# A two-layer graph network on eight cores: split products for the first pair, the attention mask added in the VectorE maximum, and new orders

## What was changed

The first pair's h is split into high and low parts like the others (`FULL = 0`), and its products with W and with the score columns are split products; the last pair reuses the first pair's buffers. The mask is no longer a product: VectorE adds it while it takes the maximum, one instruction for each head, with a sign turned (`scale=-1.0` in the exponential). `w_heads` is loaded in four loads of one head, and the second pair's x is loaded ahead of it. The bias b2 of the last pair is one bfloat16 product of three parts in place of two float32 products. All engines' orders, the PSUM banks and the fillers are new.

```diff
-FULL = 1
+FULL = 0
...
-        ht_hi, ht_lo = ([None] * FULL + [sb(f"{name}{k}", [P, C, 2 * P], F32R) for k in range(FULL, PAIRS)] for name in ("ht_hi", "ht_lo"))
+        ht_hi, ht_lo = ([sb(f"{name}{k}", [P, C, 2 * P], F32R) for k in range(PAIRS - 1)] for name in ("ht_hi", "ht_lo"))
+        ht_hi, ht_lo = ht_hi + ht_hi[:1], ht_lo + ht_lo[:1]
...
-            load_x(pair(0)); load_a_rows(); load_heads(0); load_heads(1); load_x(pair(1)); load_adj(); load_x(pair(2)); load_out(); load_x(pair(3))
+            load_x(pair(0)); load_a_rows(); load_x(pair(1)); load_head(0); load_head(1); load_head(2); load_head(3); load_adj(); load_x(pair(2))
...
             def soft_max(p, b):
 
+                if p.is_first() and b == 0:
+                    dve.wait_ge(mask_ready, 1)
                 wait(dve, "scores_leaky", p, b + 1)
-                dve.tensor_reduce(zm[p.k][:, b, :], zt[:, b, :, :], X, ALU.max, negate=True).then_inc(S["scores_max"], 1)
+                for hd in range(H):
+                    last = dve.tensor_tensor_reduce(zt[:, b, hd, :], zt[:, b, hd, :], mask[:, :], -1.0, 3.0e38, ALU.add, ALU.min, zm[p.k][:, b, hd:hd + 1])
+                last.then_inc(S["scores_max"], 1)
...
-                    act.activation(zp[:, b, hd, :], zt[:, b, hd, :], ACT.Exp, bias=zm[p.k][:, b, hd:hd + 1],
+                    act.activation(zp[:, b, hd, :], zt[:, b, hd, :], ACT.Exp, bias=zm[p.k][:, b, hd:hd + 1], scale=-1.0,
...
             def ht_high(p):
 
                 wait(act, "ht_done", p)
+                if p.is_last():
+                    wait(act, "wv_done", p, lag=PAIRS - 1)
+                    wait(act, "rows_done", p, lag=PAIRS - 1)
...
-                mm(bank.rearrange("p (h m) -> p h m", h=H), ident_bf[:, :], mask_bf[:, :].unsqueeze(1).broadcast_to([P, H, P]), True, False)
-                mm(bank.rearrange("p (h m) -> p h m", h=H), parts, rowsel[:, 0:H, :], False, False)
+                mm(bank.rearrange("p (h m) -> p h m", h=H), parts, rowsel[:, 0:H, :], True, False)
...
-                mm(both[:, part(s), :], ident_bf[:, :], mask_bf[:, :].unsqueeze(1).broadcast_to([P, len(graphs), P]), True, False)
...
                 if p.is_last():
-                    pe.wait_ge(const_rows_in, 16)
-                    for b in range(2):
-                        mm(ps[:, FFN_BANK[p.k][0], b * F:(b + 1) * F], ident[:, :], b2_bc, False, False)
+                    pe.wait_ge(b2_split, 5)
+                    mm(ps[:, FFN_BANK[p.k][0], :].rearrange("p (b o) -> p b o", b=2), rowsel[:, 0, :], b2_parts[:, :].unsqueeze(1).broadcast_to([P, 2, F]), False, False)
```

The first steps of VectorE's order and of TensorE's, before and after; in TensorE's last steps (not shown) the order before has eleven fillers in nine places between pair 3's second-layer products and the last gathers and one behind them, the new order one in all:

```diff
-            selectors(); norm1_stats(pair(0)); norm1_var(pair(0)); a_rows_split(); head_scores(0); head_scores(1); norm1_stats(pair(1))
-            norm1_stats(pair(2)); norm1_var(pair(1)); norm1_var(pair(2)); head_scores(2); head_scores(3); heads_low(0); ht_low(pair(1)); adj_cast()
+            selectors(); norm1_stats(pair(0)); a_rows_split(); norm1_var(pair(0)); norm1_stats(pair(1)); norm1_var(pair(1)); head_scores(0)
+            head_scores(1); heads_low(0); ht_low(pair(0)); head_scores(2); head_scores(3); wa_split(); ht_low(pair(1)); heads_low(1)
+            norm1_stats(pair(2)); f_rows_split(pair(0)); norm1_var(pair(2)); adj_cast(); wv_odd(pair(0), 1); mask_cast(); soft_max(pair(0), 0)
...
-            warm(12, 0); spread(0); warm(2, 1); spread(1); warm(1, 2); h_transposes(pair(0)); spread(2); spread(3); warm(2, 5); wv_unit(pair(0), 0)
-            wv_unit(pair(0), 1); wv_unit(pair(0), 2); wv_unit(pair(0), 3, bank_free=(("wa_ready", 0, 1),))
-            h_transposes(pair(1), bank_free=(("ht_copied", 0, 1),)); score_rows(pair(0), bank_free=(("wa_ready", 0, 2),))
+            warm(7, 0); spread(0); warm(5, 1); spread(1); warm(1, 2); h_transposes(pair(0)); warm(2, 3); spread(2); spread(3); warm(5, 5)
+            h_transposes(pair(1)); warm(5, 6); wv_unit(pair(0), 0); warm(4, 7); score_rows(pair(0))
+            score_rows(pair(1), bank_free=(("wa_ready", 0, 1),)); wv_unit(pair(0), 1, bank_free=(("wa_ready", 0, 2),))
+            wv_unit(pair(0), 2, bank_free=(("ht_lo", 0, 1),)); scores(pair(0), 0, bank_free=(("wa_ready", 0, 3),))
```

More of the change, by code:

```diff
@@ L29 @@
 STEP = 32
-FULL = 1
+FULL = 0
 FULL_OUT = 0
[L35 to L49, removed]
+FFN_BANK = ((7,), (1,), (4,), (1,))
+WV_BANK = ((6, 1, 2, 4,), (5, 7, 1, 6,), (5, 2, 0, 6,), (4, 2, 3, 4,))
+H2_BANK = ((2, 0, 7, 3,), (4, 7, 3, 0,), (2, 6, 7, 5,), (6, 3, 5, 6,))
+H3T_BANK = ((2,), (0,), (0,), (4, 7,))
+HIDDEN_BANK = ((6,), (2,), (6,), (2, 7,))
+HT_BANK = ((2,), (5,), (6,), (4,))
+LAST_BANK = ((1,), (5,), (1,), (5, 4,))
+M_BANK = ((5, 3,), (4, 6,), (3, 2,), (6, 0,))
+OUT_BANK = ((0,), (7,), (3,), (5, 3,))
+PROBS_BANK = ((2, 4,), (2, 5,), (2, 6,), (0, 1,))
+PROBS2_BANK = ((0,), (5,), (4,), (2, 6,))
+ROWS_BANK = ((7,), (0,), (5,), (7,))
+ROWS2_BANK = ((6,), (0,), (4,), (4,))
+SCORES_BANK = ((3, 6,), (3, 4,), (6, 4,), (7, 0,))
+SCORES2_BANK = ((5,), (0,), (3,), (2, 1,))
 A_BANK = (0, 1, 3, 4)
-WH2_BANK = ((0, 7,), (2, 0,), (4, 5,), (2, 5,))
+WH2_BANK = ((1, 5,), (1, 3,), (0, 1,), (0, 7,))
 SPLIT_FROM = {"ht_hi": FULL, "ht_lo": FULL, "heads_hi": FULL_OUT, "heads_lo": FULL_OUT}
@@ L82, in by_chunks, with by_heads @@
     return np.ascontiguousarray(a.reshape((n, P) + a.shape[1:]).swapaxes(0, 1))
-def by_halves(a, axis):
-    return np.ascontiguousarray(np.stack(np.split(a, 2, axis=axis)))
+def by_heads(a):
+    return np.ascontiguousarray(a.transpose(2, 0, 1, 3))
 def laid_out(x, adj, w_heads, a_heads, w_out, a_out, w1, b1, w2, b2, gamma, beta, l1w, l1b):
@@ L141, in build @@
         adj_f = sb("adj_f", [P, P])
-        mask_bf = sb("mask_bf", [P, P], BF16)
+        mask = sb("mask", [P, P], BF16)
         deg = sb("deg", [P, 1])
@@ L218, in build @@
         unused = sb("unused", [P, 2, F], BF16)
+        b2_rest = deg_bias
+        b2_low = unused[:, 1, :]
         a_rows, a_rest = (res[1][0:COLS, 0, k * P:(k + 1) * P] for k in range(2))
@@ L226, in build @@
         cols_landed = sem("cols_landed")
-        heads_in = [sem(f"heads_in{k}") for k in range(2)]
-        a_rows_landed, a_zeroed, a_split, a_spread = sem("a_rows_landed"), sem("a_zeroed"), sem("a_split"), sem("a_spread")
+        heads_in = [sem(f"heads_in{k}") for k in range(H)]
+        b2_split, a_rows_landed, a_zeroed, a_split, a_spread = sem("b2_split"), sem("a_rows_landed"), sem("a_zeroed"), sem("a_split"), sem("a_spread")
         out_in, ffn_in, last_in = sem("out_in"), sem("ffn_in"), sem("last_in")
@@ L354, in load_adj, with load_head @@
                 sp.dma_start(adj_i[:, :, :], adj).then_inc(adj_in, 16)
-            def load_heads(half):
-                sp.dma_start(wh[:, :, 2 * half:2 * half + 2, :], w_heads[half, :, :, :, :]).then_inc(heads_in[half], 16)
+            def load_head(hd):
+                sp.dma_start(wh[:, :, hd, :], w_heads[hd, :, :, :]).then_inc(heads_in[hd], 16)
             def load_out():
@@ L518, in _ @@
[L518 to L525, removed]
+            rstd1(pair(0)); rstd1(pair(1)); rstd1(pair(2)); soft(pair(0), 0); soft(pair(0), 1); out_low(0); rstd1(pair(3)); elu_less(pair(0), 0)
@@ new lines, in _ @@
+            out_low(1); soft(pair(1), 0); out_low(2); h2_low(pair(0), 0); elu_less(pair(0), 1); ffn_low(0); elu_less(pair(0), 2); out_low(3)
+            h2_low(pair(0), 1); soft(pair(1), 1); h2_low(pair(0), 2); elu_less(pair(0), 3); h2_low(pair(0), 3); soft(pair(2), 0); elu_less(pair(1), 0)
+            ffn_low(1); add_beta(pair(0)); soft(pair(2), 1); elu_less(pair(1), 1); elu_less(pair(1), 2); h2_low(pair(1), 0); h2_low(pair(1), 1)
+            soft(pair(3), 0); elu_less(pair(1), 3); h2_low(pair(1), 2); elu_less(pair(2), 0); h2_low(pair(1), 3); out_less(pair(0))
@@ L526, in _ @@
+            rstd2(pair(1)); ov_low(pair(2)); scale2(pair(1)); add_beta(pair(2)); hidden_low(pair(2)); rstd3(pair(1)); rstd2(pair(2))
+            add_bias(pair(1)); scale2(pair(2)); rstd3(pair(2)); add_beta(pair(3)); rstd2(pair(3)); rstd3(pair(3)); add_bias(pair(2))
             add_bias(pair(3))
@@ L550, in mask_cast @@
                 dve.wait_ge(adj_ready, 1)
-                dve.tensor_scalar(mask_bf[:, :], adj_f[:, :], 0.0, NEG, ALU.is_le, ALU.mult).then_inc(mask_ready, 1)
+                dve.tensor_scalar(mask[:, :], adj_f[:, :], 0.0, NEG, ALU.is_le, ALU.mult).then_inc(mask_ready, 1)
             def a_rows_split():
@@ L708, in soft_max2 @@
                 wait_part(dve, "scores2_leaky", p, s)
-                dve.tensor_reduce(ym[p.k][:, part(s)], yt[p.e][:, part(s), :], X, ALU.max, negate=True).then_inc(part_done("scores2_max", s), 1)
+                for b in range(2) if s is None else (s,):
+                    last = dve.tensor_tensor_reduce(yt[p.e][:, b, :], yt[p.e][:, b, :], mask[:, :], -1.0, 3.0e38, ALU.add, ALU.min, ym[p.k][:, b:b + 1])
+                last.then_inc(part_done("scores2_max", s), 1)
             def soft_sum2(p, s=None):
@@ L879, in _ @@
[L879 to L886, removed]
@@ new lines, in _ @@
```

(109 more changed lines are left out.)

144 lines of the change are left out of this document (48 added, 96 removed).

## The program it belongs to

```
h   = relu(layernorm(x))                        # x: 64 graphs x 128 nodes x 256
Wh  = h @ W[head]                               # 4 heads, 256 x 256
e   = leaky(Wh@a1 (column) + Wh@a2 (row))       # 128 x 128 scores
att = softmax(where(adj > 0, e, -1e9))
g   = elu(concat over heads (att @ Wh))         # 128 x 1024
o   = elu(the same layer, one head, W_out 1024 x 256)
y   = relu(o @ w1 + b1) @ w2 + b2 + o
x   = x + layernorm(y)*gamma + beta
h3  = relu(layernorm(x))
out = x + deg*(h3@Wi + b) + adj @ (h3@Wj)
```

## Where the time went without the edit

| | before |
|---|---|
| median of 3 runs | 133.97 us |
| profiled execution | 133.58 us |
| its span on the slowest core | 131.8 us |
| granted TensorE clock | 0.995 to 1.0 on all cores |
| busy: TensorE, VectorE, ScalarE, GpSimd | 94%, 70%, 65%, 65% |
| busy in 20 to 100 us of 80: TensorE, VectorE | 80.0, 56.3 us |

### One profiled run, no edit

The page is one execution under the profiler, slowest core; times in us unless marked ns, Lnnn a source line. Parts: engine busy times, 40 slices in busy tenths (PEclk is TensorE's granted clock), DMA queues, the critical chain, the costliest instruction groups (busy, mean ns, idle before and its releaser), DMA issues. The chain is left out here.

```text
span 131.8 us, 2612 instructions; the slowest of 8 cores (129.6 to 131.8 us)
## 1 busy us (share of the span) xinstructions
PE 124.4 (94%) x816; PEld 100.7 (76%) x816; DVE 92.1 (70%) x279; ACT 85.6 (65%) x218; POOL 85.6 (65%) x118
## 2 busy tenths in 40 slices
PE   4999989999999999999999999999999899999980
PEld 1374437687898999889999899999988677865840
DVE  2657949899829653872473953977889985789790
ACT  7244669999999998688378747559435665241510
POOL 3300720309589989886999879999997895352520
PEclk9999999999999999999999999999999999999997
DMA  3799894000000000000000000000000020000222
GB/s 82 164 295 322 205 325 164 0 5 0 2 0 5 0 0 2 0 5 0 0 0 7 2 0 0 0 5 0 0 0 0 5 80 2 0 0 0 80 79 85
DMA packets 2749, 6.33 MB, mean 48 GB/s; under 512 B 416, under 2 KB 816, under 8 KB 2608
## 3 DMA queue, kind: packets, MB, share of 16 engines
q1 hardware_dynamic: 2736, 6.17, 15.7%
HBM read 5.12 MB, written 1.05 MB: 47 GB/s over the span
## 5 line engine op out<-in xcount | busy, mean ns | idle before, releaser
L448 POOL TENSOR_TENSOR h_lo<-lend,h_hi 128x512 fp32r<-128x512 f32 x16 | 20.5, 1284 | 1.9 <-ACT h_hi L994 1.9
L1155 PE MATMUL ps<-wo_hi,h_hi 128*128 128x256 f32 x64 | 19.5, 304 | 0.0
L1155 PE MATMUL ps<-wo_hi,h_lo 128*128 128x256 f32 x64 | 18.1, 282 | 0.0
L1155 PE MATMUL ps<-wo_lo,h_hi 128*128 128x256 f32 x64 | 18.0, 282 | 0.0
L693 DVE SCALAR_TENSOR_TENSOR lend<-lend,ps 128x512 f32<-128x512 f32 x16 | 10.8, 683 | 9.8 <-POOL lend L455 7.3
L1155 PE MATMUL ps<-at,wv 128*128 128x128 f32 x128 | 17.2, 276 | 0.0
L1155 PEld LDWEIGHTS ps<-at,wv 128*128 128x128 f32 x128 | 15.8, 191 | 0.3 <-issue 0.2
L1138 PE MATMUL ps<-ident_bf 128*128 128x512 bf16 x30 | 11.6, 484 | 1.9 <-POOL ident_bf L402 1.9
L965 ACT ACTIVATE lend<-lend,zm 128x128 f32<-128x128 f32 x32 | 12.4, 397 | 0.1
L1155 PEld LDWEIGHTS ps<-wo_lo,h_hi 128*128 128x128 f32 x64 | 12.2, 191 | 0.0
L1155 PEld LDWEIGHTS ps<-wo_hi,h_hi 128*128 128x128 f32 x64 | 12.2, 190 | 0.0
(11 more groups left out here) (194 smaller groups left out, 355.1 us busy)
## 6 DMA issues: line engine op xcount, KB each, us to landing
xa<-in_all SPq DMA_DIRECT2D x4, 256.0 KB, 8.0
lend<-in_all SPq DMA_DIRECT2D x2, 512.0 KB, 6.9
wo<-in_all SPq DMA_DIRECT2D x1, 1024.0 KB, 12.3
rows_bc<-in_all SPq DMA_DIRECT2D x1, 768.0 KB, 13.0
out<-res SPq DMA_DIRECT2D x3, 256.0 KB, 2.1
l1w_sb<-in_all SPq DMA_DIRECT2D x1, 512.0 KB, 13.4
ffn_sb<-in_all SPq DMA_DIRECT2D x1, 512.0 KB, 14.0
out<-res SPq DMA_DIRECT2D x2, 128.0 KB, 2.5
```

The costliest lines, as they stand in the source:

```text
L448: pool.tensor_tensor(h2_lo[:, u, :, :].rearrange("p c n -> p (c n)"), h2v[u % 2][:, :], h2_hi[:, u, :, :].rearrange("p c n -> p (c n)").bi ...
L1155: return pe.matmul(out_, lhs, rhs, start=start, stop=stop)
```

## Timing with the edit

The kernel now needs 6.3% more time.

The changed kernel takes 142.44 us (median of 4 runs, 141.93 to 143.13) against 134.06 us of the kernel before on the same chip: the ratio is 1.063, 95% interval 1.057 to 1.069. It is 8.4 us slower.

What follows compares the result with a forecast made beforehand. TensorE was taken to set the pace from about 20 us on. Gains of 1.8 + 0.5 + 0.6 + 0.5 us, less 1.2 for the start and 0.2 for longer maxima, made 2.0 us: 132.0 us, range 130.2 to 133.9.

Steps and rivals of the forecast that it cites:

- the four instructions: First-layer maximum on VectorE: four instructions replace one of 0.68 us, 0.9 to 1.2 us, up to 4 us in all.
- the 0.6 us that TensorE saves at the end: Closing stretch: one bfloat16 product of 0.23 us replaces two float32 products of 1.03 us, leaving perhaps 0.6 us.
- 1.8 us of first-layer mask products: First attention layer: eight mask products removed from TensorE, at 0.23 us each, give 1.8 us.
- 0.5 us of second-layer ones: Second layer: its smaller mask products removed from TensorE give about 0.5 us more.
- The fillers: Before the last product: eleven late fillers go, up to 0.23 us each, most where TensorE would wait; counted 0.5 us.
- The start: Pair 0's split products wait for W's low parts; units near 12.8 and 18 us, order 1.2 us behind by about 27.
- The strongest way to the other side: Start: full VectorE delays pair 0 some 3 us more, TensorE idles, perhaps lower clock, 135.5 us; slower by over 1%: 0.09.

## Looking back

### Why the prediction was wrong

The prediction was 132.0 us, faster, and the time is 142.4 us against 134.1 before.

**The main cause: the mask instruction on VectorE reads two operands from SBUF and waits for GpSimd.** The prediction took the four instructions at 0.9 to 1.2 us in place of one of 0.68, at most 4 us in all on VectorE, which was to fit into VectorE's gaps and cost 0.2 us at the end. That is the step that failed. Alone one takes 0.29 us, about 0.9 us for four, as estimated. Behind a GpSimd instruction one lasts until that has ended, mostly 0.68 to 1.43 us, and the 32 take 18.4 us where 8 maxima had taken 5.4. From 34 to 57 us about half of VectorE's time is theirs, and the steps behind (elu, the score rows' parts) come late for TensorE: it waits 3.07 us at once near 41 us, its clock falls behind that wait, and it is busy for 26.8 of the 30 us from 30 to 60, where it was busy for all 30. With the leaky scores left in PSUM, so that the same 32 instructions have one SBUF operand, their mean falls from 628 to 286 ns and the kernel takes 136.73 us; with the mask back as a TensorE product it takes 137.91 us. Against the kernel before beside them these are 3.0 and 4.2 us over, so 4.2 to 5.4 of the 8.4 us are this one move. In the kernel before, with its own orders, the move alone gives 141.7 us.

The Trainium skill, "SBUF — State Buffer", section "Who interferes with whom", has the rule: a VectorE instruction with two SBUF inputs contends with a GpSimd instruction that reads SBUF, and whichever comes first keeps the shared ports for its whole instruction. The trace agrees, 1.43 us beside GpSimd's 1.28 and 0.29 us without. The kernel before had few such pairs: its maximum has one operand, and most of VectorE's two-operand steps read one of them from PSUM. The number of operands isn't all, though: in the changed kernel a cast with one SBUF operand took 1.35 us beside GpSimd, while the maximum with one SBUF operand kept its 0.68 us.

**Not counted at all: the split of the b2 row on VectorE.** The prediction had only the 0.6 us that TensorE saves at the end. Five instructions on one row of 256 elements, all in SBUF, stood ahead of two elu steps. They took 2.9 us in the changed kernel, where the first waited for GpSimd and the others found it idle, and 4.6 us with the masks' operand in PSUM, where all five waited (0.54 to 1.39 us each). With the b2 row as two float32 products again the kernel with the mask product falls by 1.5 us to 136.37, although the 0.6 us come back; the one with the PSUM operand falls by 0.7 us to 135.99, within the spread of its runs.

**Work taken from TensorE does come off the end only while TensorE is what is waited for.** The prediction added 1.8 us of first-layer mask products and 0.5 us of second-layer ones as gains. They went, but TensorE's busy time was no longer the limit from 33 to 64 us: it was busy for 25.9 of the 31 us. The changed kernel was 5.0 us ahead at pair 0's first elu step and 10.6 us behind at pair 0's first scores product of the second layer.

**The closing stretch was about right.** From the last elu of the second layer to the last result it took 18.0 us before and 16.6 after, 1.4 us less, where the prediction had 1.1 for the b2 product and the fillers; with the two float32 products back it took 17.3, so b2 is 0.6 of it. The fillers were miscounted by one: the new order has one of its own ahead of the last product, so ten went and not eleven.

**The start was right in kind, somewhat short in size.** The first of pair 0's four units (one graph's h times the W of two heads) starts at 13.60 us (12.8 forecast) and the others from 18.43 (18). VectorE had the first one's operands ready at 12.65 us, as forecast; TensorE was then in a set of transposes and five fillers that the new order puts ahead of the unit. At 27.82 us TensorE has done what it had at 26.96 before, less one set of transposes (0.36 us) and one pair's score rows (0.70): 1.9 us behind, where 1.2 was counted.

**The strongest way to the other side was named for the wrong place.** The prediction's way to a slower kernel was VectorE delaying the first pair at the start, with a fall of the clock, at 135.5 us, 1.5 over before. VectorE did become the limit and the clock did fall, but from 33 us on, when GpSimd had work, and the kernel lost 8.4 us.

What stays open: with neither the slow first-layer masks nor the b2 split, 2.0 to 2.4 us over before remain (135.99 and 136.37 against 133.94 us). The start's 1.9 us would nearly fill them, but the gains at the end and on TensorE should be set against that. The new orders weren't tried apart from the split first pair, and the second layer's eight mask instructions, which still read two SBUF operands (3.0 us on VectorE in place of 1.9), stayed in every run with the new orders. Whether the mask could be had from VectorE at a gain in orders made for it is open as well: the kernel before with the mask in the maximum and one operand in PSUM took 140.4 us, with waits of 5.4 us in TensorE for banks that the maximum held, and in the new orders such a wait of 1.4 us stayed in the 135.99 us.

### What to carry to other kernels

Before moving work from a busy TensorE to a VectorE that is idle for 30% of the span, look at where its operands lie and at what GpSimd does in that stretch: here GpSimd was busy for 26.5 of the 30 us from 30 to 60 in the kernel before, and two SBUF operands turned a 0.29 us instruction into one of up to 1.43 us, while the same instruction with one operand in PSUM kept its 0.29. A mask instruction of 0.29 us and a one-row cast of 0.28 us both came to last as long as the GpSimd instruction beside them, so count instructions there, not elements. And a changed operand can move a bank's release: find out which engine frees it before and after.
